# Four-group slots with a table of their own, and the last routing inside the first slots

## The diff under test

Of the groups, four in place of five are ahead (24 slots in place of 32). Their table, `table_a`, is made from the count of the first four groups by short operations placed in steps 7 to 9; the first 24 slots read it. ScalarE copies the weights of slots 0 and 1 and starts slots 0 and 1 ahead of its own step 10; TensorE runs its step 10 behind the first layer of slot 1. The last group's rows and the chain that makes the full table are cut into pieces that VectorE runs in slots 0 to 8. GpSimd scatters half of group 6 and all of group 7 between the slots. There are 8 output buffers in place of 4, and the turned tiles and first layers use other PSUM banks. In the mixer, operations change places: the second choice of tokens runs between the operations of the root chain of step 1 in place of step 2's front, statistics of groups 5 to 7 run in the root chain of the step before, the gate's input comes ahead of the logits' maxima, the logits are scaled in two operations for four, ScalarE's `xhat` is split, the value matmuls come ahead of the outward ones, and the matmuls whose result nobody reads (`unread`) change in number and place.

```diff
-AHEAD = 5
+AHEAD = 4
+YB = 8
+TABLE_SLOT = 7
 # sync
+            routed_by(AHEAD)
+            sp.wait_ge(s_table_a, 1)
+            for u in range(XB):
+                load_slot(0, u, table_a)
             sp.wait_ge(s_cnt, 2)
             zero_rows(range(0, E // 2))
-            routed_by(AHEAD)
-            sp.wait_ge(s_tabT, 1)
             for u in range(XB):
-                load_slot(0, u)
+                load_slot(1, u, table_a)
             zero_rows(range(E // 2, E))
...
             routed_by(G)
             sp.wait_ge(s_pad, 16 * E)
             sp.wait_ge(s_ztile, 16)
+            sp.wait_ge(s_tabT, 1)
...
 # gpsimd
-                for n in range(2 * GT if g < G - 1 else 2):
+                for n in range(2 * GT):
                     scatter_tile(g, n)
+            rows_ready(G - 2)
+            for n in range(GT):
+                scatter_tile(G - 2, n)
...
             for s in range(SLOTS):
-                scatter_slot(s, s % 4)
-                if s + 2 < 2 * GT:
-                    scatter_tile(G - 1, s + 2)
+                scatter_slot(s, s % YB)
+                if s < GT:
+                    scatter_tile(G - 2, GT + s)
+                if s == GT:
+                    rows_ready(G - 1)
+                if GT <= s < 3 * GT:
+                    scatter_tile(G - 1, s - GT)
 # scalar
+                if here(s - 3):
+                    xhat(s - 3, s, range(0, 2))
                 if here(s):
                     ln_out(s)
                 if here(s - 2):
                     silu(s - 2)
+                if s == G + 1:
+                    nc.scalar.activation(warm[:, :], tokcol[:, :], ACT.Gelu_apprx_tanh)
                 if here(s - 1):
                     squares(s - 1)
                 if here(s - 3):
-                    xhat(s - 3, s)
+                    xhat(s - 3, s, range(2, GT))
...
+            def weights_ahead(n):
+                act.wait_ge(s_table_a, 1)
+                e = act.value_load(table_a[0:1, P + n:P + n + 1], min_val=0, max_val=E - 1)
+                nc.scalar.activation(w1_now[:, n % 2, :], w1_s[:, ds(e, 1), :].rearrange("p a b -> p (a b)"),
+                                     ACT.Copy).then_inc(s_w1_a, 1)
...
-            xT_out(0, 0)
-            xT_out(1, 1)
-            hidden(0, 0)
+            for s in STEPS:
+                if s == G + 2:
+                    act.wait_ge(s_wbig, 16 * (2 * E + 3))
+                    weights_ahead(0)
+                    xT_out(0, 0)
+                    weights_ahead(1)
+                    xT_out(1, 1)
+                    hidden(0, 0)
+                step(s)
 # vector, mixer steps
+            def ahead_sums():
+                dve.wait_ge(s_tiles, 2)
+                nc.vector.tensor_scalar(jump_a[:, 0:E - 1], tiles_of[:, 0:E - 1], -float(P), float(REGION), ALU.mult, ALU.add)
+                nc.vector.tensor_tensor(tri_a[:, :, :], tiles_of[:, 0:E].unsqueeze(1).to_broadcast([P, E, E]),
+                                        lower[:, 0:E, 0:E], ALU.mult).then_inc(s_ahead, 1)
...
+            def ahead_table():
+                dve.wait_ge(s_turned_a, 1)
+                nc.vector.tensor_copy(table_a[:, :], pscore[0:1, 2, 0:2 * P]).then_inc(s_table_a, 1)
...
-                if s == 2:
-                    select(1)
                 if here(first):
                     probs(first)
+                if s == 2:
+                    index_out(1)
+                    kinds_in_order()
+                if here(mid):
+                    before_gate(mid)
+                if here(route):
+                    best_logits(route)
+                    best_experts(route)
...
                 root(s, 0)
...
+                if s == 1:
+                    choose(1, 0)
                 root(s, 1)
...
+                if s == 1:
+                    choose(1, 1)
                 root(s, 2)
...
+                root(s, 6)
+                if s == G - 1:
+                    full_reached()
+                if s == G:
+                    ahead_jumps()
+                if later:
+                    spread1(later, range(0, 1))
...
 # vector, drain
-            dve.wait_ge(s_cnt, 1)
-            seq(nc.vector.tensor_copy(count[:, :], ps_x[:, 0:E]))
...
-            rows_of(G - 1)
-            dve.wait_ge(s_tab, 3)
-            nc.vector.tensor_copy(table[:, :], ps_y[0:1, 0:2 * P]).then_inc(s_tabT, 1)
+            def table_link(k):
+                if k:
+                    dve.wait_ge(s_slot, k)
+                if k == 0:
+                    dve.wait_ge(s_cnt, 1)
+                    done = nc.vector.tensor_copy(count[:, :], ps_x[:, 0:E])
...
             for s in range(SLOTS):
-                u = s % 4
-                if s >= 4:
-                    dve.wait_ge(s_pairs[u], 16 * (s // 4))
+                u = s % YB
+                if s >= YB:
+                    dve.wait_ge(s_pairs[u], 16 * (s // YB))
+                if s == AHEAD_SLOTS - 2:
+                    dve.wait_ge(s_tabT, 1)
...
+                if 1 <= s < TABLE_SLOT:
+                    table_link(2 * s - 2)
+                if s == TABLE_SLOT + 1:
+                    table_out()
                 if s + 2 < SLOTS:
                     dve.wait_ge(s_hid, (s + 1) * HC)
                     expert.append(expert_weights(s + 2))
...
+                if s == 0:
+                    rows_of(G - 1)
+                if 1 <= s < TABLE_SLOT:
+                    table_link(2 * s - 1)
 # tensor
+                if s == 1:
+                    unread(2, ps_y)
...
                 if s == G + 1:
-                    unread(4, pscore[:, 0])
+                    pe.wait_ge(s_cols_a, 2)
+                    for k in range(2):
+                        last = pe.matmul(pscore[0:1, 2, k * P:(k + 1) * P], cols_a[:, k:k + 1], ident, start=True, stop=True)
+                    last.then_inc(s_turned_a, 1)
+                    unread(3, pscore[:, 0])
+                if here(s):
+                    value_rows(s)
                 if here(s - 2):
                     outward(s - 2)
-                if here(s):
-                    value_rows(s)
...
-                if s >= G and here(s - 2):
+                if s == G:
                     unread(11, pscore[:, 0])
+                if s == 1:
+                    unread(4, ps_y)
...
             for s in STEPS:
-                step(s)
-            pe.wait_ge(s_before, G)
-            pe.matmul(ps_x[:, 0:E], ones[:, :], before[:, :], start=True, stop=True).then_inc(s_cnt, 1)
-            unread(12, ps_r)
...
-            unread(9, ps_r)
+                if s < G + 2:
+                    step(s)
...
+            unread(6, pscore[:, 0])
...
             for s in range(SLOTS):
...
+                if s == 0:
+                    step(G + 2)
                 lower(s, expert)
+                if s == 0:
+                    totals()
+                if s == TABLE_SLOT:
+                    turn_table()
```

More of the change, by code:

```diff
@@ L268, in program @@
         s_xin = [sem(f"s_xin{u}") for u in range(XB)]
-        s_pairs = [sem(f"s_pairs{u}") for u in range(4)]
+        s_pairs = [sem(f"s_pairs{u}") for u in range(YB)]
         s_dest = sem("s_dest")
@@ L358, in routed_by, with load_slot @@
                     sp.wait_ge(s_scat[buf], 16 * 2 * GT * len(range(buf, groups, ROWBUF)))
-            def load_slot(i, u):
+            def load_slot(i, u, rows):
                 s = i * XB + u
-                row = sp.value_load(table[0:1, ds(s, 1)], min_val=0, max_val=E * REGION)
+                row = sp.value_load(rows[0:1, ds(s, 1)], min_val=0, max_val=E * REGION)
                 if exists(s - XB, SLOTS):
@@ L385, in _ @@
             sp.wait_ge(s_ztile, 16)
+            sp.wait_ge(s_tabT, 1)
             with sp.Fori(AHEAD_SLOTS // XB, SLOTS // XB) as i:
                 for u in range(XB):
-                    load_slot(i, u)
+                    load_slot(i, u, table)
             for u in range(SLOTS % XB):
-                load_slot(SLOTS // XB, u)
-            for u in range(4):
-                sp.wait_ge(s_pairs[u], 16 * len(range(u, SLOTS, 4)))
+                load_slot(SLOTS // XB, u, table)
+            for u in range(YB):
+                sp.wait_ge(s_pairs[u], 16 * len(range(u, SLOTS, YB)))
             sp.dma_start(ypair[:, 0, 0:GT // 2, :, :], pair_groups[0][:, 0:GT // 2, :, :]).then_inc(s_half0, 16)
@@ L490, in silu, with xhat @@
                 nc.scalar.activation(actT[:, :], preT[:, :], ACT.Silu).then_inc(s_act, 1)
-            def xhat(g, s):
-                act.wait_ge(s_nm2, g + 1)
+            def xhat(g, s, tiles):
                 at = GT + GT * HEADS + GT
-                if g >= ROWBUF:
-                    act.wait_ge(s_scat[g % ROWBUF], g // ROWBUF * 2 * GT * 16)
-                for j in range(GT):
+                if tiles[0] == 0:
+                    act.wait_ge(s_nm2, g + 1)
+                    if g >= ROWBUF:
+                        act.wait_ge(s_scat[g % ROWBUF], g // ROWBUF * 2 * GT * 16)
+                for j in tiles:
```

(127 more changed lines are left out.)

160 lines of the change are left out of this document (108 added, 52 removed).

## The program it belongs to

```python
# token choice: 128x256 rows of x, blocks of 128, the 16 best of each block
scores = einsum('bsd,d->bs', x, W[0]) + b[0]
h = take_along_axis(x, top 16 of each block of 128)        # 128 x 32 rows of 128
# mixer: retention over 32 tokens, 8 heads of 16
u = layernorm(h)
ret = (q k^T / 4 * decay) v          # q, k, v = u W_Q, u W_K, u W_V
h = h + silu(u @ W_G + group_norm(ret)) @ W_O
# mixture of 8 experts (hidden 512), the two best of each token
xh = layernorm(h);  xn = layer_norm(xh, ln_g, ln_b)
top_p, top_i = top_k(softmax(xn @ Wg), 2);  conf = top_p / sum(top_p)
o = gelu(xn @ W1[e] + b1[e]) @ W2[e] + b2[e]
h = h + layer_norm(xh + sum over the two of conf * o, out_g, out_b)
```

## Where the time went without the edit

| | us |
|---|---|
| median of 3 runs (374.81 to 376.20) | 374.86 |
| the profiled execution's own time | 372.57 |
| its span in the profile | 370.8 |
| TensorE busy | 315.0 (85%) |
| VectorE busy | 275.6 (74%) |
| ScalarE busy | 214.7 (58%) |
| GpSimd busy | 181.4 (49%) |
| mean granted clock of TensorE | 0.94 |

### Profiler output for the unedited kernel

The page is one execution under the profiler, slowest core; times in us unless marked ns, Lnnn a source line. Parts: engine busy times, 40 slices in busy tenths (PEclk is TensorE's granted clock), DMA queues, the critical chain, the costliest instruction groups (busy, mean ns, idle before and its releaser), DMA issues.

```text
span 370.8 us, 11866 instructions
## 1 busy us (share of the span) xinstructions
PE 315.0 (85%) x3514; PEld 276.7 (75%) x3514; DVE 275.6 (74%) x1533; ACT 214.7 (58%) x575; POOL 181.4 (49%) x189
## 2 busy tenths in 40 slices
PE   0896989869899898887769989999999999997940
PEld 0895976566686676676669989999999999996310
DVE  2896999878889998998916667677776676660893
ACT  1210237465869888633327768777877777850452
POOL 4001770027674676667725765555555455551451
PEclk9999999867969999999878999999999999998995
DMA  6999950024543521111233322222222222204932
GB/s 204 422 376 409 405 182 17 3 67 119 138 126 113 171 95 48 47 46 51 74 74 87 96 74 73 71 68 75 66 72 71 58 72 66 60 19 160 318 117 85
DMA packets 35847, 45.38 MB, mean 122 GB/s; under 512 B 6045, under 2 KB 29761, under 8 KB 33872
## 3 DMA queue, kind: packets, MB, share of 16 engines
q1 hardware_dynamic: 30448, 34.09, 28.5%
q0 software_dynamic: 5344, 10.60, 8.9%
HBM read 33.47 MB, written 11.65 MB: 122 GB/s over the span
## 4 chain that ended last, share of the span: by engine, by line
PE 50%; DVE 9%; ACT 8%; issue 5%; DMA 5%; POOL 2%; SPq 1%; ACTq 0%; POOLq 0%; DVEq 0%
PE bank L1399 18%; PE pscore L1408 17%; PE pscore L1216 4%; ACT vblk L471 3%; PE bank L1391 2%; PE bank L1307 2%; ACT xrow L498 2%; DMA arena<-pairs 2%; POOL routed L420 2%; PE pscore L1290 2%; PE bank L1262 2%; PE bank L1270 1%; DMA out<-gateT 1%; DVE prob L779 1%; PE pscore L1439 1%
## 5 line engine op out<-in xcount | busy, mean ns | idle before, releaser
L440 POOL DMA_INDIRECT pairs<-yslot,dest x71 | 74.3, 1046 | 65.4 <-DVE dest L1109 55.5
L581 ACT ACTIVATE hid<-bank,w_now 128x128 f32<-128x128 f32 x284 | 81.0, 368 | 33.4 <-PE bank L1399 33.4
L1399 PE MATMUL bank<-xT,w_now 128*128 128x128 f32 x568 | 78.7, 283 | 1.9 <-ACT xT L573 1.4
L420 POOL DMA_INDIRECT routed<-xrow,pos x64 | 62.3, 973 | 33.0 <-issue 16.8
L1408 PE MATMUL pscore<-arena,hid 128*128 x568 | 76.0, 278 | 0.4 <-ACT hid L581 0.4
L1399 PEld LDWEIGHTS bank<-xT,w_now 128*128 128x128 f32 x568 | 70.8, 196 | 4.0 <-issue 1.8
L1408 PEld LDWEIGHTS pscore<-arena,hid 128*128 128x128 f32 x568 | 70.0, 194 | 0.6 <-issue 0.6
L415 POOL DMA_INDIRECT hsel<-x,index x32 | 30.7, 960 | 65.3 <-DVE index L690 56.2
L1093 DVE COPY w_now<-arena 128x516 f32 x71 | 30.5, 430 | 28.5 <-issue 22.7
L659 DVE CUSTOM_DVE_ANT_0 arena<-arena,tokw 128x128 f32<-128x128 f32 x192 | 41.4, 287 | 8.8 <-DMA tokw<-L_tok_W 4.6
L573 ACT ACTIVATE xT<-bank,lnb,lng 128x128 f32<-128x128 f32 x71 | 33.1, 466 | 10.9 <-PE bank L1391 10.9
(11 more groups left out here) (190 smaller groups left out, 581.0 us busy)
## 6 DMA issues: line engine op xcount, KB each, us to landing
arena<-x SPq DMA_DIRECT2D x15, 1024.0 KB, 14.6
xin<-routed SPq DMA_DIRECT2D x71, 65.5 KB, 1.9
arena<-L_ffn_W SPq DMA_DIRECT2D x16, 256.0 KB
arena<-pairs SPq DMA_DIRECT2D x7, 512.0 KB, 8.8
out<-gateT SPq DMA_DIRECT2D x8, 256.0 KB, 2.3
pairs<-yslot,dest POOLq DMA_INDIRECT x71
routed<-xrow,pos POOLq DMA_INDIRECT x64, 2.4
arena<-x SPq DMA_DIRECT2D x1, 768.0 KB, 5.9
```

The costliest lines, as they stand in the source:

```text
L420: nc.gpsimd.indirect_dma_start(out=routed, out_offset=bass.IndirectOffsetOnAxis(ap=pos[:, g % ROWBUF, n:n + 1], axis=0), in_=xrow[:, g % R ...
L440: nc.gpsimd.indirect_dma_start(out=pairs, out_offset=bass.IndirectOffsetOnAxis(ap=dest[:, u:u + 1], axis=0), in_=yslot[:, u, :], in_offset ...
L581: nc.scalar.activation(hid[:, u % 2, c, :], bank[2 + u % 2][:, c * P:(c + 1) * P], ACT.Gelu_apprx_tanh, bias=w1_now[:, u % 2, HID + c:HID ...
L1399: last = pe.matmul(bank[2 + n % 2][:, c * P:(c + 1) * P], w1_now[:, n % 2, c * P:(c + 1) * P], xT[:, n % 2, :], start=True, stop=True)
```

## Measured

Faster: a run takes 5.3% less time than it did.

The changed kernel takes 355.86 us, the median of four runs (354.9 to 361.2), against 375.50 us (374.81 to 376.20) of the kernel before beside it. The ratio is 0.9468, 95% interval 0.9426 to 0.9511: 19.6 us less, where 13.9 were forecast. One of its four runs, at 361.2 us, had a lower mean granted clock (0.948) than the others (0.955 to 0.964), and the ratio is taken without it. The profiled executions have spans of 370.8 and 353.3 us.

A forecast was written before the change was run, and what follows sets the result against it. The prediction took TensorE's wait for one long chain (routing, full table, loads) before the third slot as the limit: 374.9 - 14.9 + 3.6 - 2.6 = 361.0 us, 8 times in 10 between 355.5 and 367.5.

The forecast's parts named there:

- main term: Between mixer and slots: an early table of four groups brings the third slot's first layer 14.9 us earlier, to 181.5.
- mixer's term: In the mixer: choice and statistics in root-chain gaps, fewer logit operations and a possible clock lift save 2.6 us.
- I count 2.6 us: In the mixer: the summed saving of the new operation order and added matmuls, 2.6 us.
- price of hosting: In the first nine slots: the full table's chain on VectorE makes slots about 2.35 us, giving back 3.6 us.
- GpSimd behind by some 5 us: In the slots: two scatters a slot for twelve slots put GpSimd some 5 us behind; eight output buffers cover it.
- strongest rival: Eleven mixer steps 1 us longer each, nine hosted slots at twice 1.92 us: 378 us; chance of slower 0.05.

## Looking back

### Why the direction and the main term were right, and the mixer's term too small

**The main cause: the slots no longer wait for the full table.** The forecast said that the slots of four full groups can start from a table made inside the mixer, and that the third slot's first layer would come 14.9 us earlier. From the last router matmul to it the kernel took 23.3 us before and 9.3 after, 14.0 less; with the changes to the slots alone and the old mixer it took 10.6, and the kernel 363.1 us, 0.970 of the kernel before. That is 11 of the 19.6 us. The mechanism was right, and the term off by 0.9 us.

**The mixer's term was too small.** The forecast took 2.6 us for the new order of the mixer. The traces of before and after show 5.8 us, and with the mixer's changes alone the kernel measured 0.9745 of the kernel before, 9.6 us by the ratio (0.965 to 0.984), and had its last router matmuls 7.9 us earlier. The step that failed is "I count 2.6 us": it added up small savings of VectorE and a lift of the clock by added matmuls. The savings were larger, what a held-up VectorE does to TensorE was not in the count, and the added matmuls lifted nothing where they were tried alone: six of them in the kernel before measured 1.0012. Three parts can be told apart.

First, the choice of tokens: it held VectorE for 2.92 us at the front of step 2 and costs 1.0 us between the root operations, so 1.9 us less. With it put back the next router matmuls came 1.9 us later, and the kernel took 2.0 us more by the medians and 3.4 by the ratios, with intervals that overlap.

Second, shorter steps at full clock. Step 2 with the old order (the changes to the slots alone) and with the new one (the mixer's changes alone), then step 6 of the kernel before and of the changed one; busy us of TensorE, its weight loads, VectorE, ScalarE and GpSimd, then the clock:

```profile
74.60:88.70 14.10, 10.00 (x237) 7.62 (x236) 12.23 (x55) 10.42 (x20) 6.42 (x7) 1.00 0.33 104
```

```profile
74.50:85.40 10.90, 10.90 (x271) 7.94 (x260) 9.71 (x42) 8.63 (x16) 6.37 (x7) 1.00 0.49 135
```

```profile
129.40:141.40 12.00, 10.76 (x241) 7.86 (x239) 11.64 (x72) 10.26 (x22) 7.76 (x9) 1.00 0.27 90
```

```profile
123.90:134.80 10.90, 9.97 (x199) 7.07 (x193) 10.52 (x64) 10.08 (x21) 7.52 (x8) 1.00 0.24 72
```

Step 2 is 3.2 us shorter, with the choice's 1.9 in it, and TensorE is busy throughout where it stood for 4.1 us. Step 6 is 1.1 us shorter, and VectorE, busy for 97% of it in either kernel, has 1.1 us less to do.

Third, the clock. In the kernel before, TensorE's granted clock was at the lower level for much of step 2, and again in step 4:

```profile
72.00:76.00 4.00, 2.23 (x77) 1.20 (x79) 3.49 (x17) 3.95 (x9) 0.00 (x0) 1.00 0.01 2
76.00:80.00 4.00, 2.84 (x84) 2.68 (x70) 3.33 (x10) 1.11 (x3) 0.00 (x0) 0.65 0.27 70
80.00:84.00 4.00, 3.24 (x70) 2.67 (x69) 2.09 (x11) 2.99 (x4) 2.71 (x3) 0.50 0.37 102
84.00:88.00 4.00, 4.00 (x18) 3.21 (x17) 3.04 (x18) 1.15 (x2) 2.95 (x4) 0.57 0.36 107
...
104.00:108.00 4.00, 4.00 (x135) 3.65 (x135) 3.33 (x22) 2.22 (x5) 2.98 (x4) 0.56 0.42 120
```

0.50 is 1.2 GHz of 2.4. The changed kernel in the same stretches:

```profile
72.00:76.00 4.00, 3.12 (x140) 2.87 (x139) 3.25 (x18) 3.90 (x9) 0.00 (x0) 0.96 0.02 4
76.00:80.00 4.00, 4.00 (x78) 3.58 (x78) 3.13 (x13) 1.64 (x4) 2.16 (x3) 0.61 0.53 151
80.00:84.00 4.00, 4.00 (x25) 2.52 (x24) 3.30 (x17) 3.49 (x7) 3.09 (x4) 1.00 0.50 132
84.00:88.00 4.00, 4.00 (x140) 2.94 (x140) 3.58 (x19) 3.03 (x7) 3.09 (x4) 1.00 0.44 118
...
104.00:108.00 4.00, 3.88 (x27) 2.50 (x26) 3.87 (x23) 3.94 (x10) 3.09 (x4) 1.00 0.55 143
```

From 72 to 76 us TensorE was busy for 2.23 of 4 us before and for 3.12 after. The clock fell in both behind that, and was back at 80 us in the changed kernel and at 88 us in the kernel before. What the clock costs shows where the order is the same: the old order takes 14.1 us for step 2 at 1.00 (above), and in the kernel before 16.1 us at 0.68:

```profile
74.30:90.40 16.10, 12.75 (x231) 10.43 (x231) 12.05 (x52) 9.30 (x18) 7.54 (x8) 0.68 0.33 93
```

Steps 3 to 6 together, in the kernel before, in the changed one, and with the changes to the slots alone, which has the old order:

```profile
90.40:141.40 51.00, 46.45 (x964) 34.76 (x963) 46.65 (x288) 41.67 (x87) 31.71 (x33) 0.93 0.42 123
```

```profile
86.70:134.80 48.10, 44.29 (x954) 32.15 (x959) 45.42 (x280) 40.68 (x84) 31.88 (x34) 0.96 0.44 130
```

```profile
88.70:142.70 54.00, 50.59 (x958) 39.16 (x956) 47.05 (x288) 40.87 (x85) 32.88 (x35) 0.81 0.40 117
```

The old order takes 51.0 us at 0.93 and 54.0 at 0.81. So the gain beyond step 2 is both: shorter steps, and a clock that in these executions stood higher. That the new order is what holds the clock is not shown. Over steps 3 to 6 the six traces with it have 0.96 five times and 0.93 once, and the three with the old order 0.93, 0.87 and 0.81; but the old order had the full clock in step 2 once. Nor do the six added matmuls of step 1 explain it: without them the changed kernel measured 0.9607, with runs from 355.6 to 369.0 us, and its trace, of the quickest, has the same 0.96.

The Trainium skill, page "TensorE: Matmul & The Clock Gate", part 1, says that "the default state is throttled, and activity releases the throttle", and that the same kernel varies between runs. The traces agree with both: in the changed kernel the clock was back at 80 us behind 4 us with TensorE busy throughout, and three kernels with the same instructions up to the end of the mixer (the changed one, the one with four output buffers and the one with the table's chain in front of the slots) had their last router matmuls at 167.3, 165.9 and 170.5 us, with mean granted clocks of 0.94, 0.98 and 0.92 from step 3 to there.

**The price of hosting was too high.** The forecast gave back 3.6 us, since the table's chain of 5.3 us goes on running on VectorE inside the slots. From the third to the last slot the kernel lost 1.0 us, 133.0 to 134.0. With the chain in one piece in front of the slots the third slot came 4.9 us later and the next ten slots took 21.6 us instead of 22.1: inside the slots the chain costs half a microsecond, as its operations mostly fill time in which VectorE waits in any case. The 1.0 us is a balance: eight output buffers took two waits for a scatter (1.6 us) out of these slots, and the third and fourth slot together took 5.5 us, where two of the steady slots take 3.8. (Nine slots from 1.92 to 2.35 us would be 3.9 us, not 3.6; it changes little.)

**GpSimd behind by some 5 us, covered by eight buffers: right.** Slot 11's output was ready at 201.2 us and its scatter started at 207.2, 6.0 us later. With four buffers VectorE waited for the scatters in slots 11 and 13 to 16, and from the third to the last slot it took 3.7 us more; the kernel took 1.7 us more by the medians and 3.4 by the ratios, with intervals that overlap. With eight there is no such wait.

**The strongest rival did not come about.** It had every mixer step 1 us longer and the hosted slots at half clock, for 378 us; its own terms, 11 us and nine times 1.92 us on top of the gain of 14.9, would give 388. Step 6 became 1.1 us shorter, and of the first layers only the fourth slot's ran at the lower clock (1.91 us instead of 1.06).

**Not in the forecast:** the end after the slots takes 1.3 us more, though no line of it was changed; 20 of its matmuls take 10.62 us there and 8.91 before. It is likely no effect of the change: with the mixer's changes alone the end took 41.2 us, with four buffers 41.1, and with the choice of tokens put back 44.2.

The forecast was 361.0 us with 355.5 as its lower bound, and 355.86 was measured, so the range held by 0.4 us only. In the traces the mixer gave 3.2 us more than forecast, hosting took 2.6 less, the third slot gained 0.9 less and the end took 1.3 more. The last three nearly cancel, by luck, and what is left of the miss is the mixer's term.

### What to carry to other kernels

When a later stage needs only part of what an earlier one makes, give that part its own small table and let the full one be made behind the first units of work: 14 us of waiting went, for half a microsecond of hosting. Put short independent operations between the links of a dependent chain on VectorE rather than in front of it: 2.9 us became 1.0. And where TensorE's clock is low in a stage, look first for the engine that it waits for: with that order changed, step 2 went from 14.1 to 10.9 us at full clock, while six filler matmuls alone gave nothing.

### What the runs showed of the hardware

- VectorE starts a root operation 0.24 us after the one it depends on (72.13, 72.37), each 0.20 us long. With an independent operation in between, the root operations stand 0.33 us apart (71.09, 71.42), and the operation between, 0.29 us long by its record, adds 0.09 us. The Trainium skill, page "VectorE: DVE Perf Modes", section "The DRAIN you can't avoid", says of eight copies, 13.88 us together with a semaphore after each or after the last alone, that "the semaphore costs nothing extra here". In this chain of short operations an independent start comes 0.12 us after the one before it (71.21 after 71.09) and a waited-for one 0.24, so waiting on the operation just before costs 0.12 us, and for such operations the measurement decides.
- With the same instructions the last router matmuls came at 165.9, 167.3 and 170.5 us in three traces; a change of the mixer's end under some 5 us can't be read from one pair of traces, and the ratio of timed runs for the mixer's half was uncertain by 1% either way.
